# The norm of a recurrent state, taken by a recursion from the error in place of a sum over the state

**Profiler page.** How to read it: one execution, slowest core, us unless ns; L and a number is a source line. 1 busy time by engine, 2 the same in 40 slices (tenths; PEclk the granted TensorE clock), 3 DMA queues, 4 the chain that set the end, 5 groups by cost and what they waited for, 6 DMA issues and landing times. The chain is left out here.

```text
span 6258.4 us, 173182 instructions
## 1 busy us (share of the span) xinstructions
PE 4807.1 (77%) x67664; PEld 3029.3 (48%) x67664; DVE 4095.6 (65%) x6192; ACT 4296.0 (69%) x8831; POOL 2539.7 (41%) x1027
## 2 busy tenths in 40 slices
PE   1000049999999999987777789999999999868779
PEld 0000026666666666653333356666666666634444
DVE  5555567677777776746555567677677777656876
ACT  4333337777777777756999867777777777658668
POOL 0000035556555555622444366555655556400000
PEclk6555569999999999987666689999999999979889
DMA  1000012222222222210000022222222222100000
GB/s 50 0 0 0 0 51 55 66 58 66 57 67 59 64 59 65 61 41 1 1 0 0 18 50 64 62 63 63 64 60 66 62 64 60 47 9 3 0 3 8
DMA packets 181346, 248.30 MB, mean 40 GB/s; under 512 B 52076, under 2 KB 80232, under 8 KB 180072
## 3 DMA queue, kind: packets, MB, share of 16 engines
q1 hardware_dynamic: 176264, 221.95, 14.3%
q10 hardware_dynamic: 4320, 15.73, 0.9%
HBM read 43.50 MB, written 5.24 MB: 8 GB/s over the span
## 5 line engine op out<-in xcount | busy, mean ns | idle before, releaser
L402 PE MATMUL PS<-arena 128*128 128x512 f32 x2304 | 1230.8, 620 | 68.1 <-ACT arena L760 37.4
L1085 POOL TENSOR_TENSOR lns<-arena 128x1024 f32<-128x1024 f32 x192 | 560.0, 2917 | 1062.1 <-DVE arena L970 963.6
L1085 POOL TENSOR_TENSOR arena<-arena 128x1024 f32<-128x1024 f32 x192 | 593.7, 3092 | 440.6 <-DVE arena L970 440.6
L959 DVE TENSOR_REDUCE arena<-arena 128x32 f32<-128x2048 f32 x192 | 438.9, 2286 | 411.6 <-ACT arena L760 411.6
L1455 PE MATMUL PS<-arena 128*128 128x512 f32 x8 | 6.4, 971 | 801.5 <-DVE arena L1389 801.5
L461 PEld LDWEIGHTS PS<-arena 64*64 64x64 f32 x24576 | 501.2, 139 | 161.1 <-issue 150.1
L461 PE MATMUL PS<-arena 64*64 64x32 f32 x24576 | 529.9, 226 | 31.3 <-issue 30.3
L1088 POOL TENSOR_TENSOR lnc<-arena 128x1024 f32<-128x1024 f32 x192 | 531.7, 2769 | 0.0
L759 ACT ACTIVATE arena<-PS 128x512 f32<-128x512 f32 x768 | 478.7, 623 | 46.0 <-PE PS L402 33.9
L1088 POOL TENSOR_TENSOR arena<-arena 128x1024 f32<-128x1024 f32 x192 | 505.7, 2634 | 0.0
L2412 POOL TENSOR_TENSOR arena<-arena 128x1024 f32<-128x1024 f32 x128 | 298.0, 2358 | 475.1 <-ACT arena L2261 475.1
(11 more groups left out here) (267 smaller groups left out, 11216.6 us busy)
## 6 DMA issues: line engine op xcount, KB each, us to landing
arena<-arena SPq DMA_DIRECT2D x2880, 64.0 KB, 2.0
arena<-in_L_ffn_Wqkv ACTq DMA_DIRECT2D x30, 512.0 KB, 4.1
arena<-in_L_ffn_Wo SPq DMA_DIRECT2D x48, 128.0 KB, 2.8
scratch<-arena SPq DMA_DIRECT2D x4, 1024.0 KB, 4.9
arena<-scratch SPq DMA_DIRECT2D x4, 1024.0 KB, 8.0
arena<-in_L_ffn_W SPq DMA_DIRECT2D x12, 341.0 KB, 3.0
arena<-in_L_ffn_Wqkv SPq DMA_DIRECT2D x6, 512.0 KB, 4.8
arena<-in_ffn_scales SPq DMA_DIRECT2D x12, 128.0 KB, 3.0
```

The source lines that it names most:

```text
L402: pe.matmul(PS[:, QKV + bank, :], xs[uu % 2][:, par * P:(par + 1) * P], w, start=True, stop=True).then_inc(qkv_ready, 1)
L959: dve.tensor_reduce(nrm[:, 3, :], h3(sq), AX_X, ALU.add).then_inc(norm2_own, 1)
L1085: pool.tensor_tensor(halves(heads(t2)), halves(heads(raws[par]))[:, :, ::-1, :], sine, ALU.mult)\
```

**Timings so far.**

- Time, median of 3: 6260.62 us (6244.44 to 6261.02)
- Profiled execution, time / span: 6260.15 us / 6258.4 us
- VectorE busy: 4095.6 us (65%)
- ScalarE busy: 4296.0 us (69%)
- TensorE busy: 4807.1 us (77%)
- Stretch 130 to 820 us: VectorE / ScalarE / TensorE busy: 371.94 / 248.70 / 0 us of 690

**Computes.**

```python
k = _l2norm(k); v = _l2norm(v)
dec = sigmoid(decay); et = sigmoid(eta)
max_norm = math.sqrt(Dd) * 2.0                 # Dd = 8, so max_norm**2 = 32
def step(state, rkv):
    r_t, k_t, v_t = rkv
    pred = einsum('bhij,bhj->bhi', state, k_t)
    err = pred - v_t
    state = dec * state - et * (err[..., :, None] * k_t[..., None, :])
    n = maximum(sqrt(sum(state * state, axis=(-2, -1), keepdims=True)), 1e-08)
    state = state * where(n > max_norm, max_norm / n, 1.0)
    wkv = einsum('bhij,bhj->bhi', state, r_t)
    return (state, wkv)
```

**Change tried.** With unit vectors k and v the state's squared norm follows from the one before: norm2' = (F decay)^2 norm2 + sum over i of err_i (alpha err_i + beta v_i), where alpha and beta v are made ahead of the loop (`a0_alpha`, `a0_bv`). On VectorE, `grow9` holds alpha err + beta v in eight columns and the carried norm in a ninth, `err9` the error and a one, and a product of the two with a summed output gives norm2'/32. VectorE then takes the maximum with 1 for ScalarE, and min(norm2' decay^2, decay^2) as the next ninth column. ScalarE keeps the logarithm and the exponential, and takes over the product `a0_DF`; the square with its sum and the Relu go. The constant `eps` grows by two columns that nothing in these lines reads.

```diff
@@ -1327,39 +1327,62 @@
             dve.tensor_scalar(a0_KEs, a0_K, a0_head[:, 3:4], None, ALU.mult).then_inc(s_unit, 1)
             dve.memset(a0_H[:, 0:HD8 * HD8], 0.0).then_inc(s_unit, 1)
             dve.memset(a0_F[:, 0:1], 1.0).then_inc(s_unit, 1)
-            dve.wait_ge(s_unit, 5)
-            prod = a0_step[:, 0:64].rearrange("p (i j) -> p i j", j=HD8)
-            outer = a0_step[:, 64:128].rearrange("p (i j) -> p i j", j=HD8)
-            pred = a0_step[:, 128:136]
-            err = a0_step[:, 136:144]
+
+            decay, minus_eta = a0_head[:, 2:3], a0_head[:, 3:4]
+            cross, own, decay2 = a0_head[:, 4:5], a0_head[:, 5:6], a0_head[:, 6:7]
+            dve.tensor_scalar(cross, decay, minus_eta, 2.0 / MAX_NORM2, ALU.mult, ALU.mult).then_inc(s_unit, 1)
+            dve.tensor_scalar(own, minus_eta, minus_eta, 1.0 / MAX_NORM2, ALU.mult, ALU.mult).then_inc(s_unit, 1)
+            dve.tensor_scalar(decay2, decay, decay, None, ALU.mult).then_inc(s_unit, 1)
+            dve.tensor_copy(a0_DF[:, 0:1], decay).then_inc(s_unit, 1)
+            dve.tensor_tensor(a0_tmp, a0_K, a0_K, ALU.mult).then_inc(s_unit, 1)
+            dve.wait_ge(s_unit, 10)
+            dve.tensor_reduce(a0_alpha, a0_tmp.rearrange("p (d t) -> p t d", t=T), AX_X, ALU.add).then_inc(s_unit, 1)
+            dve.tensor_scalar(a0_bv, a0_V, cross, None, ALU.mult).then_inc(s_unit, 1)
+            dve.memset(a0_step[:, 128:160], 0.0).then_inc(s_unit, 1)
+            dve.wait_ge(s_unit, 13)
+            dve.memset(err9[:, 8:9], 1.0).then_inc(s_unit, 1)
+            dve.tensor_scalar(a0_alpha, a0_alpha, own, cross, ALU.mult, ALU.add).then_inc(s_unit, 1)
+            dve.sem_inc(scan_step, 9)
+            dve.wait_ge(s_unit, 15)
             with dve.Fori(0, T // STEPS) as turn:
                 for q in range(STEPS):
                     g = turn * STEPS + q
-                    n = turn * STEPS * 6 + 6 * q
+                    n = turn * STEPS * 9 + 9 * q + 9
+                    m = turn * STEPS * 3 + 3 * q + 4
                     col = ds(g, 1)
                     kj = r3(a0_K)[:, :, col].rearrange("p j o -> p o j").broadcast_to([P, HD8, HD8])
                     ke = r3(a0_KEs)[:, :, col].rearrange("p j o -> p o j").broadcast_to([P, HD8, HD8])
                     before = a0_H[:, ds(g * 64, 64)]
                     after = a0_H[:, ds(g * 64 + 64, 64)]
+
+                    dve.wait_ge(scan_step, n - 1)
                     dve.tensor_tensor(prod, before.rearrange("p (i j) -> p i j", j=HD8), kj, ALU.mult)\
                        .then_inc(scan_step, 1)
                     dve.wait_ge(scan_step, n + 1)
                     dve.tensor_reduce(pred, prod, AX_X, ALU.add).then_inc(scan_step, 1)
-
-                    dve.wait_ge(scan_norm, turn * STEPS * 4 + 4 * q + 4)
+                    dve.wait_ge(scan_norm, m - 1)
                     dve.wait_ge(scan_step, n + 2)
                     dve.scalar_tensor_tensor(err, pred, a0_F[:, col], r3(a0_V)[:, :, col].rearrange("p i o -> p (i o)"),
                                              ALU.mult, ALU.subtract).then_inc(scan_step, 1)
-                    dve.tensor_scalar(a0_DF[:, col], a0_F[:, col], a0_head[:, 2:3], None, ALU.mult)\
-                       .then_inc(scan_step, 1)
                     dve.wait_ge(scan_step, n + 3)
+                    dve.scalar_tensor_tensor(grow9[:, 0:8], err, a0_alpha[:, col],
+                                             r3(a0_bv)[:, :, col].rearrange("p i o -> p (i o)"),
+                                             ALU.mult, ALU.add).then_inc(scan_step, 1)
                     dve.tensor_tensor(outer, err.rearrange("p (i o) -> p i o", o=1).broadcast_to([P, HD8, HD8]),
                                       ke, ALU.mult).then_inc(scan_step, 1)
+                    dve.wait_ge(scan_step, n + 4)
+                    dve.scalar_tensor_tensor(a0_step[:, 160:169], err9, 1.0, grow9, ALU.mult, ALU.mult,
+                                             accum_out=a0_small[:, 0:1]).then_inc(scan_step, 1)
+                    dve.wait_ge(scan_norm, m)
                     dve.wait_ge(scan_step, n + 5)
                     dve.scalar_tensor_tensor(after, before, a0_DF[:, col], a0_step[:, 64:128],
                                              ALU.mult, ALU.add).then_inc(scan_step, 1)
                     dve.wait_ge(scan_step, n + 6)
-            dve.wait_ge(scan_norm, 4 * T + 4)
+                    dve.tensor_scalar(a0_small[:, 1:2], a0_small[:, 0:1], 1.0, None, ALU.max).then_inc(scan_step, 1)
+                    dve.tensor_scalar(grow9[:, 8:9], a0_small[:, 0:1], decay2, decay2, ALU.mult, ALU.min)\
+                       .then_inc(scan_step, 1)
+            dve.wait_ge(scan_step, 9 * T + 9)
+            dve.wait_ge(scan_norm, 3 * T + 4)
 
             W3 = r3(a0_tmp)
             part = T // 4
@@ -1395,6 +1418,13 @@
                 dve.tensor_tensor(chunk(XO, c), chunk(XO, c), chunk(a0_G, c), ALU.add)
 
         a0_KEs = a0.take(N)
+        a0_bv = a0.take(N)
+        a0_alpha = a0.take(T)
+        prod = a0_step[:, 0:64].rearrange("p (i j) -> p i j", j=HD8)
+        outer = a0_step[:, 64:128].rearrange("p (i j) -> p i j", j=HD8)
+        pred = a0_step[:, 128:136]
+        err, err9 = a0_step[:, 136:144], a0_step[:, 136:145]
+        grow9 = a0_step[:, 145:154]
         a0_big = arena[:, a0.at:a0.at + (T // 4) * 64]
         a0.take((T // 4) * 64)
 
@@ -1418,22 +1448,18 @@
             act.activation(a0_rn, a0_rn, ACT.Ln, scale=float(2 ** 24)).then_inc(s_rn, 1)
             act.wait_ge(s_rn, 1)
             act.activation(a0_rn, a0_rn, ACT.Exp, bias=eps[:, 1:2], scale=-0.5).then_inc(s_rn, 1)
-            act.wait_ge(s_unit, 5)
+            act.wait_ge(s_unit, 15)
             with act.Fori(0, T // STEPS) as turn:
                 for q in range(STEPS):
                     g = turn * STEPS + q
-                    n = turn * STEPS * 4 + 4 * q + 4
-                    act.wait_ge(scan_step, turn * STEPS * 6 + 6 * q + 6)
-                    after = a0_H[:, ds(g * 64 + 64, 64)]
-                    act.activation(a0_step[:, 192:256], after, ACT.Square, accum_out=a0_small[:, 0:1])\
+                    m = turn * STEPS * 3 + 3 * q + 4
+                    act.wait_ge(scan_step, turn * STEPS * 9 + 9 * q + 17)
+                    act.activation(a0_small[:, 2:3], a0_small[:, 1:2], ACT.Ln).then_inc(scan_norm, 1)
+                    act.wait_ge(scan_norm, m + 1)
+                    act.activation(a0_F[:, ds(g + 1, 1)], a0_small[:, 2:3], ACT.Exp, scale=-0.5).then_inc(scan_norm, 1)
+                    act.wait_ge(scan_norm, m + 2)
+                    act.activation(a0_DF[:, ds(g + 1, 1)], a0_F[:, ds(g + 1, 1)], ACT.Identity, scale=a0_head[:, 2:3])\
                        .then_inc(scan_norm, 1)
-                    act.wait_ge(scan_norm, n + 1)
-                    act.activation(a0_small[:, 1:2], a0_small[:, 0:1], ACT.Ln, bias=eps[:, 3:4],
-                                   scale=1.0 / MAX_NORM2).then_inc(scan_norm, 1)
-                    act.wait_ge(scan_norm, n + 2)
-                    act.activation(a0_small[:, 2:3], a0_small[:, 1:2], ACT.Relu).then_inc(scan_norm, 1)
-                    act.wait_ge(scan_norm, n + 3)
-                    act.activation(a0_F[:, ds(g + 1, 1)], a0_small[:, 2:3], ACT.Exp, scale=-0.5).then_inc(scan_norm, 1)
             act.wait_ge(s_stat, 9)
             act.activation(a0_small[:, 42:43], a0_small[:, 41:42], ACT.Ln, bias=eps[:, 0:1]).then_inc(s_rn, 1)
             act.wait_ge(s_rn, 3)
```

More of the change, by code:

```diff
@@ L106, in shape_constants @@
         "c_only": ((np.arange(P)[:, None] % 32) // 8 == np.arange(4)[None, :]).astype(np.float32),
-        "c_eps": np.tile(np.array([[1e-5, 12 * np.log(2.0), 1e-6, 1e-12]], np.float32), (P, 1)),
+        "c_eps": np.tile(np.array([[1e-5, 12 * np.log(2.0), 1e-6, 1e-12, -1.0, 1.0]], np.float32), (P, 1)),
     }
@@ L142, in program @@
         mean_w = sb("mean_w", P)
-        eps = sb("eps", 4)
+        eps = sb("eps", 6)
         PS = ctx.enter_context(nc.psum_tensor("PS", [P, 8, CH], F32))
```

**Forecast.** The prediction took the 256-step serial loop to be bound by a ring through VectorE and ScalarE. 23 us saved in the loop less about 8 us of preparation gave 15 us: 6245 us, 6175 to 6315 in 8 of 10 cases.

**Outcome.** The edit saved 1.4% of the run time.

The changed kernel takes 6173.07 us (median of 4 runs, 6158.46 to 6179.65), 0.9858 of the kernel before, 95% interval [0.9834, 0.9882]. The two medians, 6252.53 (4 runs) and 6173.07, lie 79 us apart (their quotient is 0.9873); the ratio 0.9858 makes it about 89 us. Forecast were 15. The profiled execution took 6179.65 us, its span is 6177.9 us.

The account below looks back on a forecast made before the run.

Parts of the forecast that it names:

- Which ring binds: In the serial loop of 256 steps: the 2.74 us step is bound through ScalarE, afterwards by VectorE at 2.65 us.
- What left ScalarE's ring: In each loop step: square and readout (0.19 us) leave ScalarE; its tail from logarithm to next error falls 1.13 to 0.80.
- The Relu's part: In ScalarE's tail from the logarithm to the next error: the Relu takes about 0.33 of 1.13 us.
- the step that failed: VectorE's load per step: 1.87 us to the reduction's end, plus 0.6 to 0.8 for new operations, gives about 2.55.
- The other case that the prediction named: On VectorE: operations start 0.31 us apart, so a step needs 2.85 us or more, time 6300; slower had chance 0.33.
- The branch: The loop's branch, every fourth step: 0.35 us more idling, 0.09 on average.
- The readout: Accumulator readout added on VectorE in each step: priced by ScalarE's 0.19 us as an upper bound, partly overlapped.
- The preparation: Ahead of the loop: one more reduction like that of 3.59 us and two more full passes, about 8 us lost.

**Why the prediction had the direction right and the size wrong.**

The main cause of the gain: before the change each of the 256 steps, 2.74 us from one error to the next, waited for a ring through ScalarE (error, new state, square and sum, logarithm, Relu, exponential, next error). The change cuts that ring to about 2.22 us, worked out from the rows, so that VectorE's own ring of 2.35 us (error, new state, product with k, its reduction, next error; 2.50 with the loop's branch) sets the step. The scan went from 706.36 to 612.34 us. With 8.1 us more of preparation that is 85.9 us less, and the medians fell from 6252.53 to 6173.07 us, ratio 0.9858 [0.9834, 0.9882]. The forecast of 6245 us had a step of 2.65 us; it is 2.39 on average.

**Which ring binds: right.** The prediction said that ScalarE's ring set the old step and that VectorE would set the new one. In the changed kernel, putting a Relu back between ScalarE's logarithm and exponential delayed the exponential by 0.24 us and lengthened the step by only 0.10, with 6183.05 us in all; so ScalarE had 0.14 us to spare. A cut of 0.06 us on VectorE's ring (the product of factor and decay made on VectorE again, and with it one wait less ahead of the new state) shortened the step by 0.05 (2.35 to 2.30).

**What left ScalarE's ring: right in kind.** From the error to the logarithm it is 1.42 us instead of 1.61. The square and its readout are gone: from the new state to the logarithm it is 0.39 us instead of 0.81. Against that the new state itself comes 0.23 us later, 1.03 instead of 0.80 behind the error, and the maximum that the logarithm waits for stands behind it in VectorE's order. From the logarithm to the exponential it is 0.32 instead of 0.65. From the exponential's start to the earliest next error it is 0.48 as before (0.20 of its own, 0.28 to hand over; 0.47 with the Relu put back, where the error waits for it). The sum is 2.22 us against 2.74.

The Relu's part was priced at 0.33 us; it is 0.23: leaving only the Relu out of the old kernel, so that a norm below the limit is no longer left alone, shortened the scan by 59.8 us, 0.23 a step, and gave 6193.41 us. The 0.33 lay between the starts of Relu and exponential. But the exponential starts 0.13 us behind the end of the operation ahead of it with the Relu and without; only the Relu's own 0.20 and the 0.03 in front of it go. The other 0.10 between logarithm and exponential goes with the logarithm's own record, 0.20 us against 0.29, which before had a bias and a scale; that share was read from the rows and not run alone.

The two parts of the change do not add. The recursion with the Relu kept shortens the scan by 75.1 us (706.36 to 631.30), leaving out the Relu alone by 59.8, both together by 94.0 and not 134.9: leaving out the Relu saves 0.23 us a step in the old kernel and only 0.07 in the new one, where VectorE binds.

**The size: the step that failed.** The prediction took VectorE's 1.87 us from the error's start to the reduction's end, added the durations of what was new, 0.6 to 0.8 us, and 0.09 for the branch, and came to a step of 2.65. The added durations were read well: 0.23, 0.16, 0.08, 0.15 and 0.27, less 0.21, is 0.68. But the way from the error to the end of the reduction grew by only 0.30, to 2.17 us. In the other direction, the prediction put nothing between the reduction's end and the next error; there it is 0.18 us. So the step is 1.87 + 0.30 + 0.18, and 0.04 for the branch: 2.39. The other case that the prediction named, 0.31 us for each operation and 2.85 a step, did not come either. By distances between starts:

| Stretch of VectorE's ring, us | before | after |
|---|---|---|
| error to the first operation that waits for it | 0.39 | 0.41 |
| from there to the outer product | 0 (it is the outer product) | 0.15 |
| outer product to state | 0.41 | 0.47 |
| state to the next product with k | 0.55 | 0.62 |
| product to its reduction | 0.30 | 0.30 |
| sum | 1.65 | 1.95 |

The product that makes `grow9`, 0.23 us long, cost 0.15, because the outer product starts before its record ends. The summed product and its readout went between the outer product and the state for 0.06 us, the maximum and the minimum between the state and the next product for 0.07: in both places VectorE had been idle already while it waited. And the product of factor and decay that left for ScalarE had cost nothing: with it put back on VectorE the way from the error to the next dependent operation was 0.42 us instead of 0.41, and the kernel took 6143.93 us, less than with the whole change. With one more copy of the 0.27 us minimum in each step the step grew by 0.01 us: the next product, which had started 0.35 us behind the minimum, started 0.18 behind it, so a gap of 0.17 took the copy up. With four more copies the step grew by 0.55, since each took 0.18 and the gap was full.

**The branch.** The prediction charged 0.35 us to every fourth step. It costs 0.15 there in the changed kernel, and nothing that the steps show in the kernel with four more copies of the minimum (2.90 us in every step): it runs in part while the last small operations still work. The old kernel's steps, 2.76 us on average, had 0.02 us that the prediction's 2.74 left out.

**The readout.** It was priced by ScalarE's 0.19 us as an upper bound; VectorE's takes 0.08, behind the 0.16 of its product. The Trainium skill, "VectorE: DVE Perf Modes", section "Two Vector instructions with no wait between them", counts an accumulator output as two instructions; the trace agrees, with 0.16 us for the product and a row of its own of 0.08 us.

**The preparation: right.** Estimated at 8 us, measured at 8.1.

**What stays open.** The kernel with the product back on VectorE is 29 us below the changed one by medians, but its scan is only 14.0 us shorter; the traces do not say where the rest lies. The 75.1 us of scan that the change saves with the Relu kept are the recursion's and the logarithm's lost bias and scale together; how they divide was not run.

**What to carry to other kernels.**

On a chain of small dependent operations, add distances from start to start and not durations: first mark the stretches in which the engine executes nothing (here 0.18 us between the error and the operation that waits for it, and 0.17 us ahead of the next product), and put new independent operations there: they cost next to nothing until the gap is full. Draw each ring that meets at the slow point with its own length. The step falls only to the second longest ring, so two cuts on the first do not add, and the next gain lies on the ring that binds now.

**What was not expected of the hardware.**

- A wait that is met already seems not to be free. In the changed kernel the state's update stands behind two waits, one of them for ScalarE's product of factor and decay, which had ended 1.02 us before; in the kernel that makes this product on VectorE it stands behind one. The register work ahead of it takes 93 ns with two and 65 with one, and the update starts 0.21 and 0.15 us behind the readout. The wait was not taken out alone, and the register work explains only 0.03 of the 0.06 us, so this cause is likely and not shown. From the trace by line, first of the changed kernel (the sequencer's register work ahead of the update; count, then duration in ns as least/median/most):

```profile
L1378 DVEq FUSED_REGOPS  x256: 93/93/99, 87.4 to 696.6; - x128
```

then of the kernel that makes the product on VectorE:

```profile
L1378 DVEq FUSED_REGOPS  x256: 65/65/65, 86.7 to 682.3; - x128
```

  The Trainium skill, "VectorE: DVE Perf Modes", section "Rules for kernel authors", advises for chained operations to minimize their number and not the semaphores. Here the measurement says otherwise as long as a gap is open: an operation more cost 0.01 us a step, and an operation more with a wait less saved 0.05. Four more cost 0.55, so behind a full gap the number does count.
- Identical operations of 0.27 us that wait for nothing start 0.18 us apart on VectorE (0.73 us for four copies of the minimum).
